# Attention products in pairs of 64 rows, with VectorE work moved to GpSimd and ScalarE

## The diff under test

Scores and maxima are made of products of 64 rows. Two heads of a quad lie in rows 0 to 63 and 64 to 127 of the same tiles, and their products follow each other directly, each into a bank of its own. The maxima no longer ride in the score product: a second product with a matrix of ones adds them into the same bank. Scores have four banks; maxima, weighed values and all that was in `misc` go through a ring of four banks in one fixed order. The values are weighed two key tiles at once, in two halves per quad, which GpSimd adds. GpSimd also splits the maxima, x and q into high and low parts and normalizes the rows, which VectorE (and ScalarE in part) did. x is stored to DRAM four times rather than twice and q twice as before; each half of a tile's q rows is loaded by two transfers. The maxima's transfers are issued from ScalarE's queue, one store and two loads per quad.

```diff
+PAIRS = 2
+ROWS = 2
 BLK = 16
 VW = 32
-KM = 96
-KS = KM + 2
+KM = 4 * D
...
-    q_stack = [sb(f"q_stack{g}", [P, QUAD, T], F32R) for g in range(QUADS)]
-    x_stack = [sb(f"x_stack{g}", [P, QUAD, T], F32R) for g in range(QUADS)]
+    q_stack = [sb(f"q_stack{g}", [P, PAIRS, T], F32R) for g in range(QUADS)]
+    x_stack = [sb(f"x_stack{g}", [P, PAIRS, T], F32R) for g in range(QUADS)]
+    max_stack = [sb(f"max_stack{u}", [P, PAIRS, T], F32R) for u in range(2)]
+    max_ones = sb("max_ones", [P, 1, P], F32R)
+    x_mid = sb("x_mid", [P, E])
+    one = sb("one", [P, 1])
...
-    scores = [pb(f"scores{k}", [P, T]) for k in range(3)]
-    max_bank = [pb(f"max_bank{k}", [P, T]) for k in range(3)]
-    pv = pb("pv", [P, T])
-    misc = pb("misc", [P, T])
+    scores = [pb(f"scores{k}", [P, T]) for k in range(QUAD)]
+    ring = [pb(f"ring{k}", [P, T]) for k in range(4)]
...
-    IN_STEP = {(0, 0): "x0", (0, 1): "q0", (0, 2): "rows3", (0, 3): "turn0",
-               (1, 0): "turn1", (1, 1): "proj0", (1, 2): "rows0", (1, 3): "proj1",
-               (2, 0): "x1", (2, 1): "q1", (2, 2): "rows1", (2, 3): "v0",
-               (3, 0): "v1", (3, 2): "rows2"}
-    ALL = list(IN_STEP.values())
+    IN_STEP = {(0, 1): ("x0", "rows3"), (0, 3): ("q0", "x1", "turn0"), (1, 1): ("rows0",), (1, 3): ("v0", "turn1"),
+               (2, 1): ("q1", "rows1"), (2, 3): ("proj0",), (3, 1): ("v1",), (3, 3): ("rows2", "proj1")}
+    ALL = [kind for kinds in IN_STEP.values() for kind in kinds]
...
+    TILES_IN_RING = []
+    for g in range(QUADS):
+        for j in range(TT):
+            TILES_IN_RING += [("max", g, QUAD * j + k) for k in range(QUAD)]
+            if j % 2 == 0:
+                TILES_IN_RING.append(("pv", g, j // 2))
+            else:
+                TILES_IN_RING += IN_STEP[g, j]
+    TILES_IN_RING += [None] * (-len(TILES_IN_RING) % len(ring))
...
+    POOL_STEP = {(0, 0): ("maxima", "values0", "halves", "x0"), (0, 1): ("values1",), (0, 3): ("values2",),
+                 (1, 0): ("maxima", "q0", "values3"), (1, 1): ("halves", "x1"), (2, 0): ("maxima",),
+                 (2, 1): ("halves",), (2, 2): ("deviation",), (2, 3): ("q1",), (3, 0): ("maxima", "normal0"),
+                 (3, 1): ("halves", "normal1"), (3, 2): ("normal2",), (3, 3): ("normal3",)}
...
+            def split_maxima(i, g, start):
+                u, n = g % 2, QUAD * TT
+                pool.wait_ge(m_used, n * (i + 1))
+                if not start:
+                    pool.wait_ge(m_turned, i - 1)
+                pool.tensor_tensor(max_cols[u][:, 0:n].bitcast(F32R), neg_max[u][:, :],
+                                   one[:, :].broadcast_to([P, n]), ALU.mult).then_inc(m_split, 1)
+                pool.wait_ge(m_split, i + 1)
+                pool.tensor_tensor(max_cols[u][:, n:2 * n].bitcast(F32R), neg_max[u][:, :],
+                                   max_cols[u][:, 0:n], ALU.subtract).then_inc(m_low, 1)
...
+            def add_halves(i, g):
+                pool.wait_ge(pv_begun, i + 1)
+                pool.wait_ge(pv_ended, i + 1)
+                pool.tensor_tensor(pv_rows[g % 2][:, :], pv_more[:, :], pv_rows[g % 2][:, :], ALU.add)\
+                    .then_inc(pv_summed, 1)
+            def split(kind, b):
+                a = int(kind[1])
+                at, high, low, high_done, low_done = (
+                    (raw[0], xh, xl, xh_done, x_low) if kind[0] == "x" else
+                    (raw[1], qh, ql, qh_done, q_low))
+                pool.wait_ge(kept_used, use(kind, b, BY_ACT) + 1)
+                pool.wait_ge(stored[a], STORES * (b + 1))
+                pool.tensor_tensor(high[:, a, :], at[:, :], one[:, :].broadcast_to([P, T]), ALU.mult).then_inc(high_done, 1)
+                pool.wait_ge(high_done, HALVES * (b + 1) + a + 1)
+                pool.tensor_tensor(low[:, a, :], at[:, :], high[:, a, :].bitcast(F32), ALU.subtract)\
+                    .then_inc(low_done, 1)
+            def normalize(d, s):
+                if s == 0:
+                    pool.wait_ge(rstd_done, d + 1)
+                    pool.wait_ge(misc_ready, use("x1", d - 2) + 1)
+                else:
+                    pool.wait_ge(xn_done, TT * d + s)
+                pool.tensor_tensor(x_mid[:, :], x_all[:, bass.ds(d * TT + s, 1), :].rearrange("p o e -> p (o e)"),
+                                   mean_var[:, s, 0:1].broadcast_to([P, E]), ALU.subtract).then_inc(x_centred, 1)
+                pool.wait_ge(x_centred, TT * (d - 2) + s + 1)
+                pool.tensor_tensor(xn[:, s, :].rearrange("p (a d h) -> p a d h", d=D, h=HH),
+                                   x_mid[:, :].rearrange("p (a h d) -> p a d h", d=D, h=HH),
+                                   rstd[:, s:s + 1].unsqueeze(2).unsqueeze(3).broadcast_to([P, HALVES, D, HH]),
+                                   ALU.mult).then_inc(xn_done, 1)
...
             def load_stacks(b, g):
                 a, h0 = g * QUAD // HH, g * QUAD % HH
-                sp.wait_ge(x_stored[a], 32 * (b + 1))
-                sp.wait_ge(q_stored[a], 32 * (b + 1))
-                for k in range(4):
-                    src = q_split[bass.ds(b, 1), a, k // 2, :, h0:h0 + QUAD, :]
-                    sp.dma_start(q_stack[g][D * k:D * k + D, :, :].bitcast(F32), src.rearrange("o d h t -> (o d) h t"))\
-                      .then_inc(stack_loaded[g], 16)
-                for k in range(2):
-                    src = x_split[bass.ds(b, 1), a, :, :, h0:h0 + QUAD, :]
-                    sp.dma_start(x_stack[g][2 * D * k:2 * D * k + 2 * D, :, :].bitcast(F32),
-                                 src.rearrange("o l d h t -> (o l d) h t")).then_inc(stack_loaded[g], 16)
-            def store(c, a, dst, name, high, low, stored):
-                sp.wait_ge(misc_used, use(name, c - 1) + 1)
-                for k, t in enumerate((high, low)):
+                sp.wait_ge(stored[a], STORES * (b + 1))
+                for m in range(ROWS):
+                    h = h0 + PAIRS * m
+                    src = x_rows[bass.ds(b, 1), a, :, :, h:h + PAIRS, :]
+                    sp.dma_start(row_tile(x_stack[g], m).bitcast(F32),
+                                 src.rearrange("o k d h t -> (o k d) h t")).then_inc(stack_loaded[g], 16)
+                    src = q_rows[bass.ds(b, 1), a, :, :, h:h + PAIRS, :]
...
-            def load_maxima(i, b, g):
-                sp.wait_ge(m_turned, i + 1)
-                for r in range(TT):
-                    sp.dma_start(max_rows[bass.ds(i, 1), :, r, :].rearrange("o c t -> (o c) t"),
-                                 max_turned[g % 2][32 * r:32 * r + 32, :]).then_inc(max_stored, 16)
-                sp.wait_ge(max_stored, 16 * TT * (i + 1))
-                sp.dma_start(q_stack[g][96:KS, :, :].bitcast(F32),
-                             max_rows[bass.ds(i, 1)].rearrange("o (l h s) r t -> (o l) h (s r t)", l=2, h=QUAD))\
-                  .then_inc(max_loaded[g], 16)
...
-            def max_scores(i, b, g, h, tiles, start):
-                if h == 0 and tiles[0] == 0:
-                    pe.wait_ge(stack_loaded[g], STACK * (b + 1))
-                for s in tiles:
-                    bank, back = bank_of(g, TT * h + s)
-                    if not (start and TT * h + s < 3):
-                        pe.wait_ge(m_used, QUAD * TT * i + TT * h + s - back + 1)
-                    pe.matmul(max_bank[bank][:, :], q_stack[g][0:KM, h, s * P:(s + 1) * P],
-                              x_stack[g][0:KM, h, :], start=True, stop=True).then_inc(m_ready, 1)
-            def key_scores(i, g, j, h, start):
-                bank, back = bank_of(g, QUAD * j + h)
-                if not (start and j == 0 and h < 3):
-                    pe.wait_ge(p_ready, QUAD * (TT * i + j) + h - back + 1)
-                pe.matmul(scores[bank][:, :], x_stack[g][0:KS, h, j * P:(j + 1) * P],
-                          q_stack[g][0:KS, h, :], start=True, stop=True).then_inc(s_ready, 1)
-            def weigh_values(i, b, g, j, start):
-                pe.wait_ge(p_ready, QUAD * (TT * i + j + 1))
-                if j == 0:
+            def max_scores(b, g, n):
+                c, q = b + (g + 2) // QUADS, (g + 2) % QUADS
+                p, s = divmod(n, TT)
+                tiles = [("max", g, ROWS * n + m) for m in range(ROWS)]
+                if n == 0:
+                    pe.wait_ge(stack_loaded[q], STACK * (c + 1))
+                for semaphore, count in room(tiles, b):
+                    pe.wait_ge(semaphore, count)
+                for m in range(ROWS):
+                    pe.matmul(bank(tiles[m])[:, :], row_tile(q_stack[q], m)[:, p, s * P:(s + 1) * P],
+                              row_tile(x_stack[q], m)[:, p, :], start=True, stop=True).then_inc(m_ready, 1)
+            def key_scores(i, g, j, p, start):
+                if not (start and j == 0):
+                    pe.wait_ge(p_ready, QUAD * (TT * i + j - 1) + ROWS * p + ROWS)
+                for m in range(ROWS):
```

(213 more changed lines are left out.)

346 lines of the change are left out of this document (149 added, 197 removed).

## The computation

```python
def layernorm(x):                       # eps 1e-5
    return (x - mean(x)) / sqrt(var(x) + eps)

def attention(x, w_att, wv_w, wv_b, out_w, out_b):      # 16 heads of 16 channels
    x_h = x.reshape(b, t, 16, 16).transpose(0, 2, 1, 3)
    xw = einsum('bhtd,hde->bhte', x_h, w_att)
    att = softmax(einsum('bhte,bhse->bhts', xw, x_h) / sqrt(16))
    vx = (x @ wv_w.T + wv_b) in heads
    o = einsum('bhts,bhsd->bhtd', att, vx)
    return o back in rows @ out_w.T + out_b

x = x + attention(layernorm(x), ...)
x = x + fp4_linear(silu(fp4_linear(y, w_gate)) * fp4_linear(y, w_up), w_down)   # y = layernorm(x)
```

## Where the time went without the edit

| what | value |
| --- | --- |
| median of the timed runs | 1645.03 us (1640.6 to 1647.64) |
| profiled execution, its span | 1643.6 us |
| PE busy over the span | 1573.4 us, 96% |
| DVE busy over the span | 1397.6 us, 85% |
| ACT busy over the span | 842.4 us, 51% |
| POOL busy over the span | 328.4 us, 20% |
| DMA engines' mean busy share in attention, 400 to 680 us | 0.53 |

### One profiled run, no edit

The page is one execution under the profiler, slowest core; times in us unless marked ns, Lnnn a source line. Parts: engine busy times, 40 slices in busy tenths (PEclk is TensorE's granted clock), DMA queues, the critical chain, the costliest instruction groups (busy, mean ns, idle before and its releaser), DMA issues. The chain is left out here.

```text
span 1643.6 us, 30806 instructions
## 1 busy us (share of the span) xinstructions
PE 1573.4 (96%) x7850; PEld 990.7 (60%) x7850; DVE 1397.6 (85%) x2849; ACT 842.4 (51%) x1714; POOL 328.4 (20%) x448
## 2 busy tenths in 40 slices
PE   3499999999999999999999999869999999999998
PEld 3255655655655655655655655446666666666666
DVE  7588888888888888888888887269999999999996
ACT  2166566566566566566566566623333333333332
POOL 2601101101101101101101101023334433344332
PEclk8589999999999999999999999979999999999999
DMA  4735455455455455455455455000000000000000
GB/s 162 154 81 131 93 117 130 92 117 130 92 117 130 92 117 128 93 117 127 94 117 127 94 105 133 3 0 17 16 13 16 16 16 16 13 16 16 16 16 20
DMA packets 67937, 127.28 MB, mean 77 GB/s; under 512 B 22592, under 2 KB 42176, under 8 KB 59456
## 3 DMA queue, kind: packets, MB, share of 16 engines
q1 hardware_dynamic: 60128, 119.53, 33.3%
q10 hardware_dynamic: 7776, 7.36, 2.1%
HBM read 81.67 MB, written 45.15 MB: 77 GB/s over the span
## 5 line engine op out<-in xcount | busy, mean ns | idle before, releaser
L938 DVE TENSOR_REDUCE neg_max<-max_bank 128x1 f32<-128x512 f32 x1024 | 660.4, 683 | 159.0 <-PE max_bank L751 158.1
L880 ACT ACTIVATE probs<-scores 128x512 f32<-128x512 f32 x1024 | 551.2, 599 | 340.8 <-PE scores L759 340.7
L759 PE MATMUL scores<-q_stack,x_stack 98*128 98x512 f32 x1024 | 448.3, 440 | 2.5 <-ACT probs L880 2.0
L751 PE MATMUL max_bank<-x_stack,q_stack 96*128 96x512 f32 x1024 | 413.7, 410 | 16.5 <-DMA x_stack<-x_split 15.1
L759 PEld LDWEIGHTS scores<-q_stack,x_stack 98*128 98x128 f32 x1024 | 193.6, 190 | 245.7 <-ACT probs L880 208.4
L1304 PE MATMUL gu_bank<-splits,f_x_T 128*128 128x352 f32 x1024 | 315.7, 462 | 2.1 <-ACT f_x_T L1282 2.1
L770 PE MATMUL pv<-probs,v_quad 128*32 128x512 f32 x2048 | 272.7, 605 | 0.0
L1304 PEld LDWEIGHTS gu_bank<-splits,f_x_T 128*128 128x128 f32 x1024 | 190.6, 191 | 98.4 <-ACT f_x_T L1282 2.7
L751 PEld LDWEIGHTS max_bank<-x_stack,q_stack 96*128 96x128 f32 x1024 | 198.8, 194 | 53.4 <-issue 15.9
L1322 PE MATMUL y_bank<-splits,h_T 128*128 128x256 f32 x640 | 148.9, 380 | 1.1 <-ACT h_T L1262 1.1
L1262 ACT ACTIVATE h_T<-h_bank 128x512 f32<-128x512 f32 (+1 forms) x128 | 49.0, 434 | 194.5 <-PE h_bank L1314 194.5
(11 more groups left out here) (123 smaller groups left out, 1741.6 us busy)
## 6 DMA issues: line engine op xcount, KB each, us to landing
q_stack<-q_split SPq DMA_DIRECT2D x256, 128.0 KB, 4.0
x_stack<-x_split SPq DMA_DIRECT2D x128, 256.0 KB, 6.0
x_split<-splits SPq DMA_DIRECT2D x64, 256.0 KB, 2.2
q_split<-splits SPq DMA_DIRECT2D x64, 256.0 KB, 2.6
out_dram<-x_all SPq DMA_DIRECT2D x64, 128.0 KB, 1.7
x_all<-in_L_attn_x_dram ACTq DMA_DIRECT2D x14, 512.0 KB, 6.0
max_rows<-max_turned SPq DMA_DIRECT2D x256, 4.0 KB, 4.2
splits<-gate_up_kept SPq DMA_DIRECT2D x1, 1408.0 KB, 5.8
```

What stands on the lines that cost most here:

```text
L751: pe.matmul(max_bank[bank][:, :], q_stack[g][0:KM, h, s * P:(s + 1) * P], x_stack[g][0:KM, h, :], start=True, stop=True).then_inc(m_ready, 1)
L759: pe.matmul(scores[bank][:, :], x_stack[g][0:KS, h, j * P:(j + 1) * P], q_stack[g][0:KS, h, :], start=True, stop=True).then_inc(s_ready, 1)
L880: act.activation(probs[j % 2][:, h, :], scores[bank_of(g, QUAD * j + h)[0]][:, :], ACT.Exp).then_inc(p_ready, 1)
L938: dve.tensor_reduce(neg_max[g % 2][:, TT * h + s:TT * h + s + 1], max_bank[bank_of(g, TT * h + s)[0]][:, :], AX.X, ALU.max, negate=True).t ...
```

## Measured

The kernel now needs 4.2% less time.

The kernel after the change takes 1576.38 us (median of four runs, 1574.65 to 1576.58), the kernel before it 1646.24 us (median of four runs timed beside it). The ratio is 0.958, 95% interval 0.956 to 0.960: 70 us less. The profiled execution spans 1574.5 us.

The account below looks back on a forecast made before the run. TensorE bounds attention: 3.85 us a step, less 0.48 (pairs) and 0.1 (shape changes), leaves 3.25; plus 0.15 waiting, 3.4. Saving 0.45 over 256 steps, 115 us, gives 1530 us, range 1488 to 1590.

Parts of the forecast that it names:

- the likeliest case of the forecast: In attention, both 64-row halves of a pair run side by side: six pairs cost 1.44 us a step instead of 1.92.
- The forecast's way to the other side: Row halves not side by side: twelve products of 0.24 us replace eight, 220 us more, 1865 us; chance of slower 0.11.
- The bound: TensorE bounds attention, busy for all 280 us of the window before the change, in steps of 3.85 us.
- Loading weights: Two weight loads and two 256-column products take 0.24 us, so loading both halves' weights does not lengthen a pair.
- The products: Six pairs for eight products save 0.48 us a step; weighing two key tiles at once saves an estimated 0.1 us.
- Waiting: 0.15 us a step added in attention for nearly full TensorE and VectorE, four shared banks and a 2 us weighing.
- the other 0.9 us are projections, transposes and the delays at a change of shape: Part of the old 3.85 us attention step beyond attention's own products, which take 2.9 us.

## Looking back

### Why the prediction was right, and by how much it missed

The forecast was 1530 us (1488 to 1590) with 0.87 for faster; 1576.38 us were measured. Direction and range held, the gain was 70 us instead of 115.

**The main cause of the outcome is that two products of 64 rows run side by side.** That was the likeliest case of the forecast, and it holds: a pair takes 0.23 us from start to start, what one product of 96 or 98 rows took before. With nothing changed but the rows that each product contracts (128 instead of 64, so that halves can't overlap) the kernel took 1870.16 us, 294 us more than the changed kernel and 226 us more than the old one. The forecast's way to the other side, 1865 us without the overlap, was thereby measured too.

**The bound: right.** TensorE was said to bound attention before. With VectorE's maxima cut to half of their columns the old kernel took 1645.4 against 1643.75 us. So the work moved from VectorE to GpSimd is no source of the gain by itself. It brings VectorE from 3.24 us a step (235.91 us in 72.75 steps) to 2.91 us (3.05 us forecast), below TensorE's shorter step of 3.56 us. 3.24 us would be below it too, and no run left the work with VectorE, so what the move is worth after the change is not shown.

**Loading weights: right in effect.** The forecast took two loads to fit in a pair's 0.24 us. They even overlap: two loads into different row halves take 0.19 us together. The Trainium skill, "TensorEngine Tiling (Array Packing)", section "Key Properties", says that different tiles can execute weight loads and matmuls in parallel; both are seen here, for 64-row tiles of 128 columns.

**The products: right.** 0.48 us a step for six pairs instead of eight products and an estimated 0.1 us for half as many changes to the weighing: 0.58 us. Measured 3.08 - 2.51 = 0.57 us: 0.50 us by the pairs and 0.07 us by the weighing (0.93 instead of 1.00 us). The forecast had the changes of shape halved. Each step still has two, as another block stands in every step without a weighing, and its first and last pair take 0.33 us there too.

**Waiting: right in size, in part by luck.** 0.15 us a step was added for it, for nearly full engines, four shared banks and a weighing that starves VectorE; 2.5 us in a sequence of 16 steps are 0.16 us. VectorE's part is under half of these 40 us: halving its maxima in the changed kernel brought 18 us (1558.11 us). Two waits of each sequence were not in the forecast: 0.7 us for GpSimd's sum of the weighed halves, which takes 1.29 us and lies on the way to the transposes, and 0.9 us for the bank of the last projection in the ring.

**The step that failed: "the other 0.9 us are projections, transposes and the delays at a change of shape", carried over unchanged.** Transposes, q, values and projections work on 128 rows and stood before between products of 96 and 98 rows. Now their neighbours are pairs of 64 rows, and they grew from 12.3 to 14.2 us a sequence (12.6 to 14.1 us when added up block by block): 1.5 to 1.9 us, 24 to 30 us in 16 sequences. A projection's eight products hold TensorE for 1.93 us rather than 1.54 us, though about 0.2 us of that fell before on the product behind them. With every product of maxima, scores and ones in the changed kernel contracting 128 rows, the projection's eight took 1.55 us again and delayed the products behind by 0.19 us, which shows the cause. The Trainium skill, "TensorEngine Tiling (Array Packing)", section "Key Properties", says that changing the tiling mode drains TensorE; the growth seen at every border of the two shapes agrees with that. The forecast saved something on such changes at the weighing and added nothing at the other blocks. Of the 45 us between the forecast gain of 115 us and the measured 70 us, the other 15 to 21 us are some 5 us of rounding (3.4 instead of 3.42 us a step), 3 us more after the last exponential, about 3 us of lighter steps at both ends of attention, and a remainder that the reading of one sequence does not resolve.

**The added product costs less than its 120 us by count.** Without the second score product, the one with the matrix of ones, the changed kernel took 1536.74 us, 40 us less. With maxima over half of the columns as well it took 1509.16 us, 49 us less than with the halved maxima alone. Of 0.47 us a step by count TensorE frees only 0.27 us. The second pair of maxima, coming earlier, then waits for its bank of the ring: in 17 of 18 steps it starts 0.05 to 0.15 us after ScalarE or VectorE has finished reading the block ahead. In the one step whose bank is free, the four pairs left take 1.13 us, against 1.58 us for six, as the count has it. No run changed the ring alone.

**Not tried alone** are the maxima's transfers from ScalarE's queue and the doubled loads of q rows. The score products and their loads waited about 10 us for exponentials in the whole execution, and the DMA engines are as busy as before (0.53).

### What to carry to other kernels

Where TensorE is full and a contraction has 64 rows or fewer, put two of them in different row halves and issue them back to back into different banks: here a pair cost what one product did, so that six pairs took less than eight products although two of them had to be added for rows that no longer fitted. Then count the borders between the two tile shapes, not only the products: every block of 128-row work between 64-row pairs got dearer, a projection of eight products by 0.2 us, four transposes by 0.12 us. Gathering such blocks should save borders: four transposes between two other 128-row blocks took 0.43 us, alone between pairs 0.56 us. No run tried it. Work taken off an engine that does not set the pace pays only as room for the engine that does, and the price of a product in a dense stream is not what its removal gives back, as what follows may then meet a bank that is not empty yet.

### What the runs showed of the hardware

- Two 64-row products of 512 columns in different row halves: 0.23 us from start to start; two of 128 rows: 0.46 us. The weight loads of both halves: 0.19 us together.
- Eight products of 128 rows and 256 columns: 1.54 us among 96- and 98-row products and 1.55 us among 128-row ones, with 0.19 us more on the product behind; 1.93 us among 64-row pairs, whose first and last before another shape take 0.33 us.
- A pair of products whose bank was late started 0.05 us after VectorE's reading of the bank had ended, and mostly 0.14 us after ScalarE's.
- A maximum over 512 columns of PSUM took VectorE 683 ns, over 256 columns 418 ns.
- GpSimd's sum of two 128x512 tiles took 1.29 us.
